# A decoder layer with routed experts: sixteen experts written out, loop bounds loaded once, LayerNorm statistics moved into the attention stage, attention and cross stage in turn

## The diff under test

It does six things:

- `in_turn` runs attention to its end, then `prepare`, then the cross stage from its first step.
- The mean and variance of the LayerNorm ahead of the cross stage are taken in the attention stage, in a fifth lag (DVE and POOL), for all 32 sequences, instead of once per step of the cross stage.
- The experts are written out, sixteen times; every engine loads all bounds once (`inner_bounds`), and they count the tiles beyond the first of each expert.
- Product buffers and their index buffers are three sets: two by turns for the last tile of an expert, one for the others. `xt_meta` has two slots. Each step's own semaphore counts them.
- The bias `b2` lies on 16 partitions instead of in one row of 4,096, and a selecting matrix of an expert (`pick_r`) takes the place of `ones_r` in its product. Its high half is made by ACT in attention's drain.
- The 18 products over zeros near the end of the cross stage (`keep_clock`) are gone. The weights of experts 2 and 3 are asked for before `setup`, and those of experts 4 and 5 in the last two steps of the cross stage.

```diff
-def joined(attention, cross, between):
-    attention.head()
-    attention.peeled(PAIRS)
-    between()
-    attention.peeled(PAIRS + 1)
-    cross.peeled(0)
-    attention.peeled(PAIRS + 2)
-    cross.peeled(1)
-    attention.peeled(PAIRS + 3)
-    cross.head(begin=2)
-    cross.tail()
+def in_turn(attention, cross, between):
+    attention.run()
+    between()
+    cross.run()
...
+        def inner_bounds(engine):
+            return [0] + [engine.value_load(t_inner[0:1, e:e + 1], min_val=0, max_val=MAX_TILES - EXPERTS)
+                          for e in range(1, EXPERTS + 1)]
...
# SyncE
-            for e in range(2):
+            for e in range(4):
                 load_w(sp, e, e)
             sp.wait_ge(setup.sem, setup.at(0))
-            for e in (2, 3):
-                load_w(sp, e, e)
...
+                if isinstance(i, int) and i >= SEQS + 4:
+                    e = i - SEQS - 4
+                    sp.wait_ge(w_lo_s.sem, w_lo_s.at(e))
+                    load_w(sp, e + 4, e)
...
-                if tail_follows:
-                    write_tail(e + 1)
-                load(first)
+                load(begin + e)
+                if e < EXPERTS - 1:
+                    write_tail(e + 1)
...
# GpSimd, attention
+                if on(5):
+                    pool.wait_ge(q_stats.sem, q_stats.at(i - 5))
+                    pool.tensor_tensor(q_var[:], q_mv[:, :, 1], eps[:, 0:2], ALU.add)
+                    pool.tensor_tensor(q_neg[:], q_mv[:, :, 0], minus[:], ALU.mult)
+                    pool.drain()
+                    pool.tensor_tensor(q_rs[:], q_var[:], half[:, 0:2], ALU.pow)
+                    pool.drain()
+                    pool.tensor_tensor(q_rstd[:, bass.ds(2 * (i - 5), 2)], q_rs[:], plus[:], ALU.mult)
+                    pool.tensor_tensor(q_mr[:, bass.ds(2 * (i - 5), 2)], q_neg[:], q_rs[:], ALU.mult
+                                       ).then_inc(q_norm.sem, 1)
...
# GpSimd, experts: inner tiles first, then the last tile of the expert
+                with pool.If(end > begin):
+                    with pool.Fori(begin, end) as j:
+                        add(j + e, 2)
+                add(end + e, e % 2)
...
# VectorE, attention
+                if on(5):
+                    dve.drain()
+                    for b in range(2):
+                        dve.bn_stats(q_stat[:, b], res[:, bass.ds(2 * (i - 5) + b, 1), :].rearrange("p a d -> p (a d)")
+                                     ).then_inc(q_stats.sem, 1)
+                    dve.drain()
+                    for b in range(2):
+                        dve.bn_aggr(q_mv[:, b], q_stat[:, b]).then_inc(q_stats.sem, 1)
...
# VectorE, prepare
-                for half_ in range(2):
-                    at = slice(half_ * EXPERTS // 2, (half_ + 1) * EXPERTS // 2)
-                    dve.tensor_tensor(b2_r[32:33, at], b2_in[:, at], b2_r[0:1, at].bitcast(F32), ALU.subtract)
+                dve.tensor_tensor(b2_r[32:32 + EXPERTS], b2_in[:], b2_r[0:EXPERTS].bitcast(F32), ALU.subtract)
...
# VectorE, cross
-                if norms and has(i - 1):
-                    dve.wait_ge(rsqrt.sem, rsqrt.at(i - 1))
-                if on(0):
-                    dve.bn_stats(n_stat[:, 0], seq(i))
...
-                if norms:
-                    dve.wait_ge(rsqrt.sem, rsqrt.at(i))
+                if on(4):
+                    dve.wait_ge(rsqrt.sem, rsqrt.at(i - 3))
...
# VectorE, experts
-                dve.wait_ge(added[k].sem, added[k].at(i))
+            def evict_last(i, e, k):
+                dve.wait_ge(summed[k].sem, summed[k].at(i))
+                if e >= 2:
+                    dve.wait_ge(added_last[e % 2][k].sem, added_last[e % 2][k].at(e // 2 - 1))
+                evict(i, e, k, e % 2)
+            def evict_inner(j, e, k):
+                dve.wait_ge(summed[k].sem, summed[k].at(j + e))
+                dve.wait_ge(added_inner[k].sem, added_inner[k].at(j))
+                evict(j + e, e, k, 2)
...
# ScalarE, cross: moved ahead, with other scale and bias
+                if on(0):
+                    if isinstance(i, int) and i < 3:
+                        act.wait_ge(q_norm.sem, q_norm.at(0 if i < 2 else PAIRS - 1))
+                    if has(i - 1):
+                        act.wait_ge(q_t.sem, q_t.at(i - 1))
+                    act.activation(x_q[:], seq(i), ACT.Identity, bias=q_mr[:, bass.ds(i, 1)],
+                                   scale=q_rstd[:, bass.ds(i, 1)]).then_inc(ln2_q.sem, 1)
...
-                if on(0):
-                    act.wait_ge(mean_r.sem, mean_r.at(i))
...
# ScalarE, experts
+            def biases(e, u):
+                act.copy(e_b1[:, u], b1_sb[:, bass.ds(e, 1)].rearrange("p a m -> p (a m)")).then_inc(b1_s.sem, 1)
+                act.copy(pick_r[u][:], picks[:, bass.ds(e, 1)].to_broadcast([P, P])).then_inc(b1_s.sem, 1)
...
# TensorE
-            def keep_clock(i, times):
-                if isinstance(i, int) and i >= SEQS + 2:
-                    for _ in range(times):
-                        pe.matmul(banks[0], ones_bf[:], fill_bf[:], start=True, stop=True)
...
-                        pe.matmul(ps_y[k], ones_r[:], b2_r[:, bass.ds(e, 1)].rearrange("p a d -> p (a d)"),
-                                  start=False, stop=False)
+                        pe.matmul(ps_y[k], pick_r[u][:], b2_r[:], start=False, stop=False)
...
# all engines, experts
-            four_experts(0, False)
-            with act.Fori(1, EXPERTS // 4 - 1) as four:
-                four_experts(four, False)
-            four_experts(EXPERTS // 4 - 1, True)
+            for e in range(EXPERTS):
+                expert(e, inner[e], inner[e + 1])
```

More of the change, by code:

```diff
@@ L197, in decoder_layer @@
         rw = sb("rw", [P, CH, EXPERTS])
-        b2_r = sb("b2_r", [P, EXPERTS, DIM], F32R)
+        b2_in = sb("b2_in", [EXPERTS, DIM])
+        b2_r = sb("b2_r", [P, DIM], F32R)
+        pick_r = [sb(f"pick_r{u}", [P, P], F32R) for u in range(4)]
         ones_r = sb("ones_r", [P, P], F32R)
@@ L315, in decoder_layer @@
         warm = step("warm", 2)
+        q_stats = step("q_stats", 4)
+        q_norm = step("q_norm")
         variances = step("variances")
@@ L410, in decoder_layer @@
         e_hl = sb("e_hl", [P, HC, ROWS], F32R)
-        e_y = [sb(f"e_y{k}", [P, DIM]) for k in range(BLOCKS)]
-        e_idx = [sb(f"e_idx{k}", [P, 1], U32) for k in range(BLOCKS)]
+        e_y = [[sb(f"e_y{n}{k}", [P, DIM]) for k in range(BLOCKS)] for n in range(3)]
+        e_idx = [[sb(f"e_idx{n}{k}", [P, 1], U32) for k in range(BLOCKS)] for n in range(3)]
         with nc.sbuf_tensor("res", [P, SEQS, DIM], F32) as res:
@@ L424, in decoder_layer @@
         b2_hi = step("b2_hi")
-        b1_s = step("b1_s")
+        b1_s = step("b1_s", 2)
         w_hi_s = step("w_hi_s", 4)
@@ L440, in decoder_layer @@
         y_out = step("y_out", BLOCKS)
-        added = [step(f"added{k}", 16) for k in range(BLOCKS)]
+        added_last = [[step(f"added_last{n}{k}", 16) for k in range(BLOCKS)] for n in range(2)]
+        added_inner = [step(f"added_inner{k}", 16) for k in range(BLOCKS)]
         x_v = x.rearrange("b t d -> t b d")
@@ L539, in load_rows @@
                     sp.wait_ge(rows_meta.sem, rows_meta.at(i - 1))
[L540 to L544 removed]
+                    sp.wait_ge(ld_meta.sem, ld_meta.at(i - 1))
+                sp.dma_start(xt_meta[:, bass.ds(i % 2, 1)].rearrange("p a k n -> p (a k) n"), from_[:, :, DIM:PAY]
+                             ).then_inc(ld_meta.sem, 16)
@@ L553, in expert @@
                     sp.wait_ge(w_lo_s.sem, w_lo_s.at(e))
[L554 to L565, removed]
@@ L567, in _ @@
-            write_tail(0)
-            four_experts(0, False)
-            with sp.Fori(1, EXPERTS // 4 - 1) as four:
-                four_experts(four, False)
-            four_experts(EXPERTS // 4 - 1, True)
-            total = sp.value_load(t_first[0:1, EXPERTS:EXPERTS + 1], min_val=EXPERTS, max_val=MAX_TILES)
-            load_rows(total, EXPERTS - 1, 0)
+                    load_w(sp, e + 4, e % 4)
+                with sp.If(end > begin):
+                    with sp.Fori(begin, end) as j:
+                        load(j + e + 1)
@@ L574, in _ @@
+            inner = inner_bounds(sp)
+            write_tail(0)
+            for w in range(4):
+                sp.wait_ge(scatter[w].sem, scatter[w].at(SEQS // 4 - 1))
+            for e in range(EXPERTS):
+                expert(e, inner[e], inner[e + 1])
+            load_rows(inner[EXPERTS] + EXPERTS, EXPERTS - 1, 0)
             sp.wait_ge(store.sem, store.at(SEQS - 1))
@@ L598, in attention @@
                     pool.memset(gw_t[:], 0.0).then_inc(cleared.sem, 1)
-            Stage(pool, PAIRS, 4, 2, attention).run()
+            Stage(pool, PAIRS, 5, 2, attention).run()
             pool.wait_ge(setup.sem, setup.at(0))
@@ L626, in _, with add @@
             pool.wait_ge(tiling.sem, tiling.at(0))
-            def add(i):
+            def add(i, n):
```

(97 more changed lines are left out.)

147 lines of the change are left out of this document (77 added, 70 removed).

## The program it belongs to

```python
# x: (32, 128, 256), ctx: (32, 128, 256), float32
x = x + attn(layernorm(x), Wq, Wk, Wv, Wo)            # 16 heads, softmax, 32 sequences of 128 rows
x = x + xattn(layernorm(x), ctx, ctx, Wi, Wf, gn)     # causal gated cross stage, 8 heads, group norm
x = x + moe(layernorm(x), router, w1, b1, w2, b2)     # E = 16 experts, top 4

def xattn(q, k, v, ...):
    # gates from [q, k, v]; csum = cumsum(log_sigmoid(f)); D = exp(csum_i - csum_j + i_j - row max), causal
    # C = (q k^T) * D / TAU;  H = C v / max(|sum C|, exp(-max));  group norm per head of H

def moe(x, ...):
    probs = softmax(x @ router_w + router_b); topw, topi = top_k(probs, 4); topw /= sum(topw)
    for e in range(16):
        out += (gelu(x @ w1[e] + b1[e]) @ w2[e] + b2[e]) * combine[:, e]      # exact gelu
```

## Baseline

| what | before |
|---|---|
| median of 3 runs | 997.18 us (996.88 to 997.81) |
| the profiled execution, time | 1001.62 us |
| the profiled execution, span | 999.8 us |
| PE (TensorE matmul) busy | 910.4 us, 91% |
| DVE (VectorE) busy | 654.9 us, 65% |
| ACT (ScalarE) busy | 603.4 us, 60% |
| POOL (GpSimd) busy | 450.7 us, 45% |
| mean granted TensorE clock | 0.954 of full speed |

### Profiler output for the unedited kernel

One profiled execution on the slowest core, in us unless ns is written; L12 is line 12 of the kernel. 1 busy time (PEld: TensorE's weight loads), 2 busy tenths in 40 slices (PEclk: granted clock), 3 DMA queues, 4 the chain that ended last, 5 costly groups with the idle time before them and its releaser, 6 DMA issues.

```text
span 999.8 us, 26378 instructions
## 1 busy us (share of the span) xinstructions
PE 910.4 (91%) x7066; PEld 860.0 (86%) x7068; DVE 654.9 (65%) x2029; ACT 603.4 (60%) x1725; POOL 450.7 (45%) x590
## 2 busy tenths in 40 slices
PE   9999957999999999994688899979999999899995
PEld 6899947989889888882578899979999999899995
DVE  7877744788888888886255565555556565475553
ACT  4555544677766767774356566656666666475662
POOL 3211100055455555557134456554665646455665
PEclk9999978999999999995789999999999999999998
DMA  6400030133333333322676655654565655545554
GB/s 199 132 0 0 1 115 18 47 111 113 113 102 107 109 110 105 110 92 99 185 170 134 157 81 89 141 124 73 85 140 88 150 116 88 108 80 90 88 89 56
DMA packets 114707, 100.34 MB, mean 100 GB/s; under 512 B 31138, under 2 KB 106018, under 8 KB 114658
## 3 DMA queue, kind: packets, MB, share of 16 engines
q1 hardware_dynamic: 87682, 61.76, 22.0%
q0 software_dynamic: 26976, 38.03, 20.5%
HBM read 52.82 MB, written 46.92 MB: 100 GB/s over the span
## 4 chain that ended last, share of the span: by engine, by line
DMA 21%; PE 19%; issue 5%; DVE 4%; POOL 4%; DVEq 1%; SPq 1%; POOLq 1%; ACT 1%; ACTq 0%
DMA out_rows<-e_y,e_idx 19%; PE psum L1252 16%; DVE e_y L976 2%; DMA xt_rows<-routed_rows 2%; PE psum L1448 2%; POOL routed_rows L619 1%; POOL tick L631 1%; POOL out_rows L632 1%; PE psum L1474 1%; SPq L450 1%; DVE e_idx L975 0%; DVEq L975 0%; DVEq L450 0%; DMA routed_rows<-pay,r_dst 0%; ACT e_xh L1182 0%
## 5 line engine op out<-in xcount | busy, mean ns | idle before, releaser
L632 POOL DMA_INDIRECT out_rows<-e_y,e_idx x144 | 236.5, 1642 | 53.3 <-issue 48.6
L1252 PE MATMUL psum<-e_xh,w_parts 128*128 (+1 forms) x1152 | 246.9, 287 | 11.7 <-issue 7.6
L1252 PE MATMUL psum<-w_parts,e_hh 128*128 128x256 f32 x1152 | 229.5, 289 | 3.0 <-DVE e_hl L968 2.8
L1189 ACT ACTIVATE e_h<-psum,e_b 128x256 f32<-128x256 f32 x288 | 134.8, 474 | 160.7 <-PE psum L1252 128.7
L1252 PEld LDWEIGHTS psum<-e_xh,w_parts 128*128 128x128 f32 x1152 | 197.0, 193 | 14.0 <-issue 13.8
L1252 PEld LDWEIGHTS psum<-w_parts,e_hh 128*128 128x128 f32 x1152 | 178.5, 191 | 6.3 <-DVE e_hl L968 5.1
L1252 PE MATMUL psum<-e_xl,w_parts 128*128 (+1 forms) x576 | 164.8, 286 | 0.0
L1252 PE MATMUL psum<-w_parts,e_hl 128*128 128x256 f32 x576 | 162.9, 283 | 0.0
L619 POOL DMA_INDIRECT routed_rows<-pay,r_dst x128 | 126.9, 991 | 45.2 <-issue 44.6
L631 POOL TENSOR_TENSOR tick<-half 1x1 f32 (+1 forms) x144 | 47.1, 327 | 194.2 <-DVE e_y L976 147.5
L962 DVE TENSOR_TENSOR e_xl<-psum,e_xh 128x512 f32 (+1 forms) x73 | 50.4, 691 | 112.5 <-ACT e_xh L1182 108.1
(11 more groups left out here) (206 smaller groups left out, 1866.7 us busy)
## 6 DMA issues: line engine op xcount, KB each, us to landing
xt_rows<-routed_rows SPq DMA_DIRECT2D x73, 256.0 KB
w_in<-w SPq DMA_DIRECT2D x32, 512.0 KB, 5.1
routed_rows<-pad SPq DMA_DIRECT2D x16, 288.0 KB, 2.7
res<-x SPq DMA_DIRECT2D x16, 256.0 KB, 2.9
c_t<-ctx_t SPq DMA_DIRECT2D x32, 128.0 KB, 2.2
c_x<-ctx_t SPq DMA_DIRECT2D x128, 32.0 KB
out_rows<-res SPq DMA_DIRECT2D x32, 128.0 KB
xt_meta<-routed_rows SPq DMA_DIRECT2D x73, 32.0 KB
```

Source lines behind the costliest of these rows:

```text
L632: pool.indirect_dma_start(out, bass.IndirectOffsetOnAxis(ap=e_idx[k][:], axis=0), e_y[k][:], None, compute_op=ALU.add).then_inc(added[k].s ...
L1189: act.activation(e_h[:, m], ps_hid[m], ACT.Gelu, bias=e_b1[:, u, m:m + 1]).then_inc(hidden_s[m].sem, 1)
L1252: mm = pe.matmul(out_, a, b, start=(first and n == 0), stop=(last and n == len(todo) - 1))
```

## On the chip

New time over old: 0.9683, so faster.

The changed kernel takes 966.22 us (median of 3, 964.46 to 966.37) against 997.18 us: ratio 0.9683, 95% interval 0.9661 to 0.9705, about 31 us less. The profiled execution has a span of 964.4 us against 999.8 us, 35.4 us less. The profiled execution of the kernel before took 1001.62 us, 4.4 us more than its median, and that of the changed kernel 966.22 us, its median; so some 4 us of the 35.4 us belong to that one execution, and where they lie in it is not known.

A forecast was written before the change was run, and what follows sets the result against it. TensorE, busy 91% of the span, was taken as the bound, so only its idle time could be won. The terms -1 - 7 + 2 - 12 - 2 + 2 gave -18 us, hence 979 us, range 963 to 994 us.

The forecast's parts named there:

- Expert stage, 12 us for the three places where four experts end: Expert stage: idling of 5.0 and 4.2 us should go with bounds in registers and rows loaded before the tail; 12 us won.
- The extra output buffers win little by themselves: Expert stage: extra output buffers gain little alone, since TensorE hardly idles between the places where four experts end.
- Earlier weights, 2 us: Start of the expert stage: earlier weights for experts 4 and 5 calm the first tiles; 2 us won.
- No filler products, 2 us lost: Start of the expert stage: without the filler the clock, already at half speed from 485 to 490 us, rises later; 2 us lost.
- Stage change, 1 us won: Attention to cross stage: TensorE's 10.0 us wait for DVE's prepare, mostly bias b2, becomes tiny; only 1 us won.
- almost all of it given back: Stage change: attention's drain without cross work and a cold cross start return nearly all the gain, leaving 1 us.
- Cross stage, 7 us won: Cross stage: the normalised query's wait, 0.30 us a step, 9 us over 32 steps, goes; 7 us counted.
- that danger: Cross stage: the next wait is close behind the one removed, so 7 us are counted of 9 us.
- Attention, 2 us lost to a fuller DVE: Attention: DVE, busy 7.89 us in 10, is nearly filled by the moved statistics; 2 us lost.
- The estimate of a fifth more work: Attention: the moved statistics add an estimated fifth to DVE's work.

## Afterwards

### Why the prediction was right in direction and low in size

The prediction was 979 us, a gain of 18 us; 966.22 us were measured, a gain of 31 us. The main cause of the gain is the expert stage, 25.1 of the 35.4 us between the profiled executions (that of before lay 4.4 us over its kernel's median). There two parts of the change carry it. The first is the second slot for the weights and indices of a tile: with one slot put back alone the stage was 16.5 us longer, and with two slots alone in the old kernel it was 8.0 us shorter. The second is the product buffers (the three sets that hold a product until it is added to the output), which need not wait for the last add: with those waits put back the stage was 9.3 us longer alone, and 11.2 us on top of four other parts. The parts do not simply add up, as the two prices of the slot show. With both, the bounds, the early weights and the order of tail and rows put back, the stage had its old length, 515.8 against 515.2 us.

- **Expert stage, 12 us for the three places where four experts end: the stalls were there, their cause was seen in part.** The prediction put them down to each engine's reading of bounds from SBUF and to the tail, the zeros written behind an expert's last row, that stood ahead of the row load in SyncE's queue. TensorE did stand still 2.9, 5.0 and 4.2 us there before, and after it neither reads a bound nor waits for rows there. Of these 12.1 us, 7.6 us were TensorE's reading of bounds and 4.5 us rows that came late. Before the late rows of the second place SyncE held the load of weights and indices for 5.1 us, until DVE had freed its single slot, then read five bounds in 3.4 us, then issued the tail. The slot is the part that the prediction did not see. And taking the bounds away won little: with them read at each four experts again TensorE waited 5.6 us at three places, but the stage was only 2.9 us longer, while its waits for DVE fell from 11.3 to 7.1 us.
- **"The extra output buffers win little by themselves", as "TensorE hardly idles" between those places: this step failed.** TensorE stood still for 37.9 us of the old expert stage, and 25.8 us of that lay outside the three places: 9.1 us were waits for rows where other experts end, 6.8 us waits for DVE. With only the waits of the product buffers put back the kernel took 978.27 us (ratio 0.9819 against 0.9683), and the stage was 9.3 us longer. DVE stood still for an add 73 times and 74.9 us in all, against 54 times and 61.5 us in the changed kernel, and behind it in its queue stood the low halves that TensorE needs next. TensorE's waits for them are short, none over 1.9 us, and spread over the stage: 22 with 13.5 us in all, against 11 with 11.3 us. Its busy time rose by 5.7 us for the same products. The Trainium skill, page "TensorE: Matmul & The Clock Gate", section "Architectural detail: the array is 16× 32×32, not 1× 128×128", says that VectorE takes its queue strictly in order. The trace agrees: the high halves were ready at 859.26 us, and DVE made the low halves from them at 861.85 us, after it had waited for an add until 861.30 us.
- **The clock in the expert stage: a gain that was left out.** The prediction took the stalls alone. In the first 100 us of the stage before, the granted clock was 0.85, 0.83, 1.00, 0.94 and 0.98 in stretches of 20 us; after, 0.84, 0.91, 1.00, 1.00 and 1.00. The kernel before also had two dips, to 0.82 at 665 to 675 us and to 0.83 at 865 to 875 us, right behind the stalls of two such places, which the changed kernel has not. With this, TensorE's busy time in the stage fell from 477.3 to 465.7 us for the same 3,888 products: 13.5 us less idle and 11.6 us less busy. With one slot put back it was 12.0 us more idle and 4.5 us more busy, so what a stall costs in clock varies.
- **Earlier weights, 2 us: no effect that can be measured.** With them asked for later again the kernel took 964.93 us (ratio 0.9709 against 0.9683, intervals that overlap).
- **No filler products, 2 us lost: no sign of it.** Before, the products over zeros ran at 470 to 480 us, but the clock was back at half speed (0.50 at 485 to 490 us) when the experts began. The first 20 us of the stage had 0.85 before and 0.84 after. No run put the filler back alone.
- **All bounds read between the stages: a cost that was missed.** SyncE reads sixteen bounds in a row, 457.8 to 467.3 us, between the tile count and the first row load. With only the first four read there the first rows were split 6.5 us earlier. This accounts for the 4.9 us by which the stretch from the last head product of the cross stage to the first expert rows grew, and it eats what the bounds win later.
- **Stage change, 1 us won: mis-sized, 10.9 us to the third step of the cross stage.** The mechanism was seen: TensorE waited 10.0 us for DVE, which stood behind bias work on one partition (DVE 4.5 us, ACT 3.6 us) that became 0.41 us on DVE. What failed was "almost all of it given back" by the drain without cross work. The cold start is there, with a wait of 4.4 us of TensorE for the first normalised query, but it did not eat the gain: with the stages interleaved again this point came 0.9 us earlier and the time did not change (965.91 us). The 10.9 us hold the lighter bias work and the moved statistics together; no run parted them.
- **Cross stage, 7 us won: mis-sized, 4.3 us.** The wait for the normalised query went from 8.2 us to nothing, but the wait for the decay arguments behind it grew from 0.6 to 12.0 us. The prediction named that danger and still gave it too little: a step went from 8.88 to 8.74 us.
- **Attention, 2 us lost to a fuller DVE: no loss seen.** The estimate of a fifth more work was near (DVE busy 35.60 of 40 us against 30.08), but TensorE was busy 40.00 of 40 us in both.

That the time still lay between 963 and 994 us is in part luck. The range left room for a larger gain, but not for the reasons that brought it: the slot, the buffers, the clock and the stage change gave more than was counted, the weights and the cross stage less, and the 4.9 us between the stages, counted nowhere, hid part of the surplus.

### What to carry to other kernels

Look at a queue that issues loads as at an engine that works in order: a small load with a single buffer holds up what stands behind it. Here it stood 5.2 us in the queue at nearly every tile and did no harm within an expert; the sign is a distance between the large loads that grows (from 6.36 to 7.43 us and more) where other work has to pass the same queue. An engine's wait for a slow DMA can count even where TensorE is busy nine tenths of the time, when the work behind it in that engine's queue feeds TensorE: here another buffer for the target of such a wait was worth more than the loop and the register reads. A wait taken out of a balanced pipeline is worth no more than the distance to the next one: of 8.2 us of waits in the cross stage, 4.3 us were won.

### What the runs showed of the hardware

- Reading a value from SBUF into a register of SyncE took about 0.6 us each when sixteen stood in a row (457.82 to 467.04 us) and 0.7 us when five did (657.66 to 661.11 us before), so reading bounds early is free only where the engine has nothing urgent behind them.
- The low half of the same bias took VectorE two instructions of 2.28 us as 1 x 2048 elements each, on one partition, and one of 0.41 us as 16 x 256 elements.
- In the old kernel two stalls of 2.3 and 2.6 us followed each other (they ended at 665.85 and 672.08 us), and the granted clock behind them was 0.50, which is 1.2 GHz, from 672 to 678 us. Single stalls of 1.75 and 1.77 us, with the bounds read at each four experts, left it at 1.00; one of 2.05 us there was followed by 0.92 at 830 to 840 us. In the expert stage TensorE's busy time for the same products ranged from 465.6 us (with the weights of experts 4 and 5 later) to 477.3 us (the kernel before).
